# Depthwise convolutions of a second layer moved to four 64x64 tiles of TensorE, in batches with a short first one

## The chip, the cores and the metric

The kernel runs on one core of one Trainium2 chip. The metric is the device time of the whole program in microseconds; three runs of the kernel before took 15236.96 to 15238.36, median 15237.65.

## The reference

Eight images of 56x56 pixels and 256 channels, fp32, go through four residual layers, each `x = x + layer(groupnorm(x))`: layer 0 is a windowed attention with a top-k, layer 1 a diffusion with depthwise convolutions, layer 2 another windowed attention, layer 3 a 3x3 convolution. The change is in layer 1:

```python
g  = relu(bn(dwconv(h, wg)))        # two depthwise 3x3 convolutions of the same input
g1 = relu(bn(dwconv(h, wg1)))
gy, gx = sobel(h)
Dx = 1 / (gy*gy/4 + 1);  Dy = 1 / (gx*gx/4 + 1)
ux = 0.5 * (roll(g, 1, axis=2) - roll(g, -1, axis=2))
vy = 0.5 * (roll(g1, 1, axis=3) - roll(g1, -1, axis=3))
Ax, Ay, Bx, By, E = g*DT, g1*DT, Dx*DT, Dy*DT, (ux+vy)*DT
D  = 1 / (1 + 2*Bx + 2*By);  c0 = 1 - 2*Bx - 2*By
cm_x, cp_x, cm_y, cp_y = -Ax+2*Bx, Ax+2*Bx, -Ay+2*By, Ay+2*By
for _ in range(5):
    prev = h
    h  = D*(c0*h0 - 2*E*h + cm_x*roll(h,1,2) + cp_x*roll(h,-1,2) + cm_y*roll(h,1,3) + cp_y*roll(h,-1,3))
    h  = h + D*(2*DT)*fsrc
    h0 = prev
return relu(bn(h))
```

Rolls of axis 2 are along a row of pixels, rolls of axis 3 along the channels. So all five steps of a row need that row alone, and only the convolutions and the sobel filter look at the rows above and below.

## The kernel before

Channels lie on the 128 partitions, two to a partition (index `q`); the free axis holds pixels. `res` is the residual stream, `xnp` the normalised input with a border of one pixel, PSUM is one tensor `bank` of eight banks of 512 fp32. Each engine's program is written out by hand; semaphores with counted stages join them, and each engine works through its list strictly in that order. One loop over the eight images holds the four layers one after the other.

Layer 1 cuts an image into 14 chunks of four rows (448 elements per partition with both q) and runs them as a software pipeline. A turn r works on up to four chunks: the steps 3 and 4 of chunk r-1, the steps 0, 1 and 2 of chunk r, the coefficients of chunk r+1, and the sobel filter and the convolutions of chunk r+2. The turns go from -2 to 14; turns 3 to 10 are four passes of a loop of two turns, the others are written out. For one chunk:

- GpSimd makes pixel differences (L1627, L1628), VectorE the sobel values from them (L1490 to L1494), ScalarE their squares (L1077 to L1080), VectorE the denominator (L1483), ScalarE scales it (L1085), VectorE takes the reciprocal (L1499) and makes the shares (L1501, L1502, L1507); ScalarE makes from these the weights `d1`, `a0`, `cF` (L1090, L1094, L1095).
- TensorE does the two depthwise convolutions (L716, `conv`) as matmuls with diagonal matrices: nine taps, two q, two filters, 36 matmuls of 128x128 by 224 columns, in two calls per turn, one into bank 2 and one into bank 3. In fp32 a matmul is two records. ScalarE evacuates each call with two activations (L1105, scale, bias and ReLU) into one of two buffers `ax1`, `ay1`.
- `flux`: TensorE takes channel differences of `ay1` (L727), GpSimd pixel differences of `ax1` (L1646 to L1648), VectorE adds them (L1514).
- VectorE scales both (L1519, L1520) and makes the coefficients (L1530 to L1539). One of them has to be shifted by a channel: TensorE turns it (L737, `turn_coef`) and ScalarE evacuates it (L1116).
- Step k: VectorE multiplies five coefficients by h (L1551 for step 0, as two instructions, from `xnp`; L1558 for the others, from PSUM), TensorE sums the products with identity and shift matrices (`sums`, L747 to L759), ScalarE copies the sum (L1112), GpSimd makes from the copy the part with h0 (L1667, L1669). After step 4 ScalarE finishes with the last batchnorm (L1124) and GpSimd adds to `res` (L1676).

The order inside a turn, TensorE: flux of r+1, sums 0 of r, conv 0 of r+2, sums 3 of r-1, sums 1 of r, conv 1, sums 4 of r-1, turned coefficient of r+1, sums 2 of r. VectorE: denominator of r+1, step 0, sobel of r+2, step 3 of r-1, shares and flux of r+1, step 1, scaling, step 4, coefficients of r+1, step 2. ScalarE: see the order rows below. The diagonal matrices are built once per image ahead of the layer from `g_w` and `g1_w`; the batchnorm constants `bnc` once in the whole program.

## Time and profile before

| what | value |
|---|---|
| median of three runs | 15237.65 us |
| the profiled execution | 15239.04 us, span 15237.4 us |
| TensorE matmuls (PE) | 12828.3 us, 84% of the span |
| TensorE weight loads (PEld) | 8581.6 us, 56% |
| VectorE (DVE) | 9866.0 us, 65% |
| ScalarE (ACT) | 5182.7 us, 34% |
| GpSimd (POOL) | 4457.0 us, 29% |
| mean granted TensorE clock | 0.833 of full speed |
| layer 1 of the first image, from its first matmul to the first of the next layer's normalisation | 854.88 to 1442.56 us |

The shares are averages over four unlike layers and say little on one of them. A time line, in microseconds from the start of the span, has the start and length of a merged group of instructions, its engine, source line, operation, destination and source, shape, count, and in brackets the idle time of the engine before it with what ended it. A line of stretches has busy time and count for each engine. 1.00 as clock is 2.4 GHz and 0.5 is 1.2 GHz.

### The profile page before, as it was taken

How to read it: one execution, taken by the hardware profiler on the slowest of the kernel's cores; microseconds unless marked ns; L12 is line 12 of the kernel's file. 1: busy time of each engine (PE TensorE's matmuls, PEld its weight loads, DVE VectorE, ACT ScalarE, POOL GpSimd, SP SyncE). 2: the span in 40 equal slices, each digit the busy share in tenths (PEclk: the TensorE clock that was granted, in tenths of full speed). 3: DMA queues.
4: the chain of work that ended last, by engine and by line, in shares of the span. 5: the costliest groups of instructions: out<-in, count | busy, mean ns of one | idle time of the engine just before them, and what ended most of it. 6: DMA issues, size and time to landing. Idle time of an engine off the chain costs nothing. (4 is left out here: it accounts for less than half of the span.)

```text
span 15237.4 us, 267690 instructions
## 1 busy us (share of the span) xinstructions
PE 12828.3 (84%) x73504; PEld 8581.6 (56%) x73504; DVE 9866.0 (65%) x27754; ACT 5182.7 (34%) x14275; POOL 4457.0 (29%) x5717
## 2 busy tenths in 40 slices
PE   6789987898779887798877989779897798977989
PEld 3466644766447664476644766447664476644766
DVE  5976359763597536975369753697537975279752
ACT  3622236222362224622146221462214622145221
POOL 1233312333123331233312333124331243312433
PEclk8789787997879978799787997879978799777997
DMA  2100321003210032100321003210132101321013
GB/s 72 50 3 16 97 58 50 1 19 95 59 49 1 22 92 60 48 1 26 90 60 46 0 27 89 62 45 0 32 85 62 43 0 35 82 64 42 0 36 83
DMA packets 1099129, 686.69 MB, mean 45 GB/s; under 512 B 583778, under 2 KB 1041650, under 8 KB 1098354
## 3 DMA queue, kind: packets, MB, share of 16 engines
q1 hardware_dynamic: 1032818, 574.39, 14.1%
q0 software_dynamic: 65536, 103.01, 2.4%
q8 instruction: 358, 5.87, 0.2%
q14 instruction: 417, 3.42, 0.1%
HBM read 496.89 MB, written 179.85 MB: 44 GB/s over the span
## 5 line engine op out<-in xcount | busy, mean ns | idle before, releaser
L1409 DVE MATCH_REPLACE8 scratch<-scratch 128x256 f32<-128x256 f32 x6272 | 2496.5, 411 | 0.0
L1405 DVE MAX8 scratch<-scratch 128x8 f32<-128x256 f32 x6272 | 2186.2, 412 | 171.4 <-ACT scratch L1000 171.0
L1615 POOL TENSOR_TENSOR scratch<-scratch 128x256 f32<-128x256 f32 x1568 | 1138.6, 726 | 3778.1 <-ACT scratch L1008 3778.1
L611 PE MATMUL bank<-mat,scratch 128*128 128x128 f32 x3136 | 862.6, 368 | 1204.2 <-POOL scratch L1615 1063.7
L611 PEld LDWEIGHTS bank<-mat,scratch 128*128 128x128 f32 x3136 | 433.8, 177 | 1833.5 <-issue 1379.3
L637 PE MATMUL bank<-vpad,diag 128*128 (+1 forms) x2016 | 1432.4, 868 | 7.4 <-ACT scratch L935 7.4
L1558 DVE TENSOR_TENSOR scratch<-scratch,bank 128x2240 f32<-128x2240 f32 x448 | 1112.7, 2484 | 273.6 <-ACT scratch L1112 155.9
L500 POOL DMA_DIRECT2D scratch<-v_dram x2048 | 1062.3, 519 | 743.4 <-issue 343.3
L1012 ACT ACTIVATE scratch<-bank 128x256 f32<-128x256 f32 x1568 | 597.9, 381 | 1161.4 <-PE bank L611 1114.9
L835 PEld LDWEIGHTS bank<-scratch 98*128 98x128 f32 x4096 | 884.5, 328 | 166.2 <-issue 166.2
L835 PE MATMUL bank<-scratch 98*128 98x49 f32 x4096 | 924.8, 412 | 29.2 <-issue 18.5
L618 PE MATMUL bank<-scratch 128*64 128x32 f32 x12544 | 817.6, 259 | 88.1 <-ACT scratch L1012 61.5
L1242 DVE TENSOR_SCALAR scratch<-bank,bias 128x392 f32<-128x392 f32 (+1 forms) x360 | 231.4, 652 | 996.9 <-PE bank L572 985.3
L618 PEld LDWEIGHTS bank<-scratch 128*64 128x64 f32 x12544 | 634.8, 171 | 424.9 <-issue 298.1
L880 PE MATMUL bank<-vpad,w3s 128*128 (+1 forms) x4032 | 796.6, 358 | 91.8 <-ACT vpad L990 91.8
L1551 DVE TENSOR_TENSOR scratch<-scratch,xnp 128x1120 f32<-128x1120 f32 x224 | 406.0, 1852 | 699.8 <-ACT scratch L1116 699.8
L637 PEld LDWEIGHTS bank<-vpad,diag 128*128 128x128 f32 x2016 | 557.9, 299 | 497.0 <-issue 474.8
L716 PE MATMUL bank<-xnp,diag 128*128 (+1 forms) x4032 | 794.0, 356 | 40.1 <-ACT xnp L911 40.1
L716 PEld LDWEIGHTS bank<-xnp,diag 128*128 128x128 f32 x4032 | 770.9, 191 | 44.2 <-ACT xnp L911 40.8
L1112 ACT ACTIVATE scratch<-bank 128x448 f32<-128x448 f32 x336 | 182.6, 543 | 1801.3 <-PE bank L759 1801.3
L1007 ACT ACTIVATE scratch<-scratch 128x256 f32<-128x256 f32 x1568 | 784.8, 501 | 0.0
L1008 ACT ACTIVATE scratch<-scratch 128x256 f32<-128x256 f32 x1568 | 782.6, 499 | 0.0
(229 smaller groups left out, 24273.9 us busy)
## 6 DMA issues: line engine op xcount, KB each, us to landing
scratch<-k_dram SPq DMA_DIRECT2D x1568, 64.0 KB, 1.8
scratch<-v_dram SPq DMA_DIRECT2D x1568, 64.0 KB, 2.1
scratch<-v_dram POOLq DMA_DIRECT2D x2048, 49.0 KB, 2.3
scratch<-k_dram SPq DMA_DIRECT2D x1024, 49.0 KB, 2.1
diag_g<-k_dram SPq DMA_DIRECT2D x1024, 49.0 KB, 2.1
scratch<-in_x SPq DMA_DIRECT2D x63, 448.0 KB, 8.2
q_dram<-scratch SPq DMA_DIRECT2D x56, 448.0 KB, 2.5
k_dram<-scratch SPq DMA_DIRECT2D x56, 448.0 KB, 3.2
```

The costliest lines, as they stand in the source:

```text
L500: pool.dma_start(v2g[TOK2 * (t % 2):TOK2 * (t % 2) + TOK2, s, i, t // 2], v2_dram[bass.ds(ids[i * TOPK + t], 1)].rearrange("r t c -> (r t) ...
L611: t = pe.transpose(bank[:, 4, c * P:(c + 1) * P], ee[:, j, c * P:(c + 1) * P], ident)
L618: m = pe.matmul(bank[64 * a:64 * a + 64, 5 + s, j * HD:(j + 1) * HD], lhsT=pt[:, j % 2, c, a * 64:a * 64 + 64], rhs=vg[:, v, c, a * P + 32 ...
L637: m = pe.matmul(bank[:, 7, 0:BLK[0]], lhsT=diag[:, t, a, :], rhs=region_view(VP0[:, a, t // 3:t // 3 + H, t % 3:t % 3 + W], 0, row), start ...
L716: m = pe.matmul(bank[:, 2 + which, q * E1:(q + 1) * E1], lhsT=d[:, t, q, :], rhs=xnp[:, q, bass.ds(c.n * ROWS1 + t // 3, ROWS1), t % 3:t % ...
L835: m = pe.matmul(bank[:, 4 + s, (2 * a + i) * TOK2:(2 * a + i + 1) * TOK2], lhsT=v2g[0:HK2, v, i, c, a * P:(a + 1) * P], rhs=pt2[0:HK2, s, ...
L880: m = pe.matmul(bank[:, b + o, 0:CHUNK], lhsT=w3s[:, t, q, o::2], rhs=parts[k][:, q, bass.ds(8 * g + t // 3, 8), t % 3:t % 3 + W], start=n ...
L1007: act.activation(er[:, j, :], rem[:, s, j, :], ACT.Exp, bias=nmax[:, s, j:j + 1])
L1405: dve.max(best[:, s, j, 8 * k:8 * k + 8], src[:, j]).then_inc(step, 1)
L1409: dve.match_replace(rem[:, s, j], best[:, s, j, 8 * k:8 * k + 8], src[:, j], REMOVED).then_inc(step, 1)
L1558: m = dve.tensor_tensor(prod[p], coef[p], bank[:, p, 0:A1].unsqueeze(1).to_broadcast([P, TERMS, A1]), ALU.mult)
L1615: pool.tensor_tensor(ee[:, j, :], ee[:, j, :], er[:, j, :], ALU.subtract).then_inc(kept.sem, 1)
```

## The change

Layer 1 alone is changed, in five places.

- *Tiles.* A convolution batch (`conv(b)`) is one filter and one q for 2n rows: nine taps, and for each tap four matmuls on the four 64x64 tiles (row group i, column group j). Tile i, j takes the channels of row group i and puts them on the partitions of column group j; the pair with i = j does the first n rows, the other the next n, into a second bank. With n = 7 a matmul has 392 columns. `GROUPS` cuts the 56 rows into 4, 10, 14, 14 and 14, with n = 2, 5, 7, 7, 7; four batches each, 20 in all, in place of 28 calls.
- *When.* `CONVS` says in which turn a batch stands on TensorE: six in turn -2, two each in -1, 0, 1, 3 and 7, one each in 4, 5, 6 and 8, none in 2 and from 9 on. `EVACS` does it for ScalarE; its pieces are dealt over four places of the turn.
- *Evacuation.* Three activations per batch: one over all partitions for the first n rows, two of 64 partitions, which also bring the channels back to their own partitions. They write two rings of 28 rows (`adv`) in place of the pairs of buffers. The batchnorm scale moves into the filter weights, and `bias1` has the bias with its halves swapped. A new stage `coef_made` guards the ring.
- *First chunk.* In turn -2 ScalarE and VectorE do denominator, scaling, shares and weights of chunk 0 there, ahead of the evacuations; before, they stood in turn -1.
- *No loop.* All turns are written out. `rr1`, `ex1`, `d1`, `s1`, `y1` move to other places in SBUF.

```diff
+RING = 28
+GROUPS = ((0, 2), (4, 5), (14, 7), (28, 7), (42, 7))
+CONVS = {-2: (0, 1, 2, 3, 4, 5), -1: (6, 7), 0: (8, 9), 1: (10, 11), 3: (12, 13), 4: (14,), 5: (15,), 6: (16,), 7: (17, 18), 8: (19,)}
+EVACS = {-2: (0, 1, 2, 3), -1: (4, 5, 6, 7), 0: (8, 9), 1: (10, 11), 3: (12, 13), 4: (14,), 5: (15,), 6: (16,), 7: (17, 18), 8: (19,)}
...
+        def batch(b):
+
+            y, n = GROUPS[b // 4]
+            return y, n, b % 4 // 2, b % 2, {2: 0, 3: 4}.get(b, 2 + 4 * (b % 2))
+
+        def batches_for(c):
+
+            return 4 * sum(y <= c.n * ROWS1 + ROWS1 - 1 for y, _ in GROUPS)
...
         def pe_layer1(pe, img):
-            def conv(c, which):
-
+            def conv(b):
+
+                y0, n, which, q, at = batch(b)
                 d = (diag, diag_g1)[which]
-                if c.back(1):
-                    pe.wait_ge(*conv_evac.at(img, 2 * c.n + which - 1))
+                if b >= 4:
+                    pe.wait_ge(*conv_evac.at(img, b - 3 if b < 6 else b - 1))
                     pe.sem_inc(passed, 1)
-                for q in range(2):
-                    for t in range(TAPS):
-                        m = pe.matmul(bank[:, 2 + which, q * E1:(q + 1) * E1], lhsT=d[:, t, q, :],
-                                      rhs=xnp[:, q, bass.ds(c.n * ROWS1 + t // 3, ROWS1), t % 3:t % 3 + W], start=t == 0, stop=t == TAPS - 1)
+                for t in range(TAPS):
+                    for i in range(2):
+                        g = slice(64 * i, 64 * i + 64)
+                        for j in range(2):
+                            s = i ^ j
+                            y = y0 + n * s + t // 3
+                            m = pe.matmul(bank[64 * j:64 * j + 64, at + s, 0:n * W], lhsT=d[g, t, q, g], rhs=xnp[g, q, y:y + n, t % 3:t % 3 + W],
+                                          start=t == 0, stop=t == TAPS - 1)
                 m.then_inc(conv_mm.sem, 1)
...
-                if r.next(2):
-                    conv(r.next(2), 0)
+                for b in todo[0:1]:
+                    conv(b)
...
-                if r.next(2):
-                    conv(r.next(2), 1)
+                for b in todo[1:]:
+                    conv(b)
...
+            def evac_conv(b, k):
+
+                y0, n, which, q, at = batch(b)
+                act.wait_ge(*conv_mm.at(img, b + 1))
+                if y0 >= RING:
+                    act.wait_ge(*coef_made.at(img, 4 if y0 == RING else 7))
                     act.sem_inc(passed, 1)
...
+                todo = [(b, k) for b in EVACS.get(r.n, ()) for k in range(3)]
+
+                def some(k):
+                    for b, i in todo[len(todo) * k // 4:len(todo) * (k + 1) // 4]:
+                        evac_conv(b, i)
...
                 if r.next(2):
                     squares(r.next(2), p)
-                    evac_conv(r.next(2), p, 0)
-                if r.next(1):
+                if r.n == -2:
+                    scaled(r.next(2))
+                    weights(r.next(2), p)
+                some(0)
+                if r.next(1) and r.n > -1:
                     weights(r.next(1), o)
+                some(1)
                 if r.next(0):
                     copy(r.next(0), p, 1)
-                if r.next(2):
-                    evac_conv(r.next(2), p, 1)
+                some(2)
                 if r.next(-1):
                     finish(r.next(-1), o)
+                some(3)
                 if r.next(1):
                     evac_coef(r.next(1), o)
...
+            for which, w in enumerate((g_w, g1_w)):
+                for q in range(2):
+                    dve.tensor_scalar(w[:, q, :], w[:, q, :], bnc[:, which, q, 0:1], None, ALU.mult)
...
+                if r.n == -2:
+                    denominator(r.next(2), p)
+                    shares(r.next(2), p)
```

TensorE at the start of layer 1, before: L716 are the convolutions, L727 the flux of chunk 0, L737 its turned coefficient.

```order
L716 MATMUL bank<-xnp,diag 128x224 [waits diag_made2,xn_v,xn_a]
...
L716 MATMUL bank<-xnp,diag_g 128x224 x18
...
L727 MATMUL bank<-att,mat 128x224 [waits conv_evac]
...
L716 MATMUL bank<-xnp,diag 128x224 [waits conv_evac]
...
L716 MATMUL bank<-xnp,diag_g 128x224 [waits conv_evac]
...
L737 MATMUL bank<-vpad,mat 128x224 [waits cy_in]
```

The same place now; L742 are the convolutions, L753 the flux, L763 the turned coefficient.

```order
L742 MATMUL bank<-xnp,diag 64x112 [waits diag_made2,xn_a,xn_v]
...
L742 MATMUL bank<-xnp,diag_g 64x112 x72
...
L742 MATMUL bank<-xnp,diag 64x280 [waits conv_evac]
L742 MATMUL bank<-xnp,diag 64x280 x35
...
L753 MATMUL bank<-vpad,mat 128x224 [waits conv_evac]
...
L742 MATMUL bank<-xnp,diag_g 64x280 [waits conv_evac]
L742 MATMUL bank<-xnp,diag_g 64x280 x35
...
L763 MATMUL bank<-vpad,mat 128x224 [waits cy_in]
```

Two batches of 280 columns now stand ahead of the flux, each with a wait for an evacuation, and two more ahead of the turned coefficient.

ScalarE at the same place, before: squares of chunk 0, evacuations, scaled denominator of chunk 0 (L1085), then squares of chunk 1.

```order
L1080 ACTIVATE att<-att 128x448
L1105 ACTIVATE att<-bank,bnc 128x224 [waits conv_mm]
L1105 ACTIVATE att<-bank,bnc 128x224
...
L1085 ACTIVATE vpad<-vpad 128x448 [waits rp_made]
L1077 ACTIVATE att<-att 128x448 [waits sobel_made]
```

Now L1108 is the scaled denominator, L1113 the first of the weights, L1129 and L1133 the evacuations.

```order
L1103 ACTIVATE att<-att 128x448
L1108 ACTIVATE att<-att 128x448 [waits rp_made]
L1113 ACTIVATE att<-att 128x448 [waits s_made]
L1117 ACTIVATE att<-att 128x448
L1118 ACTIVATE att<-att 128x448
...
L1129 ACTIVATE vpad<-bank,bnc 128x112 [waits conv_mm]
L1133 ACTIVATE vpad<-bank,bias 64x112 [waits conv_mm] x2
```

The weights of chunk 0 moved from turn -1 to a place ahead of every evacuation.

ScalarE in the second half of turn 1, before: copy after step 1 (L1112), second evacuation, finishing of chunk 0 (L1124), turned coefficient (L1116).

```order
L1112 ACTIVATE scratch<-bank 128x448 [waits summed1]
...
L1105 ACTIVATE att<-bank,bnc 128x224 [waits ex_made,conv_mm,cy_in]
L1105 ACTIVATE att<-bank,bnc 128x224
...
L1124 ACTIVATE vpad<-bank,bnc 128x224 [waits summed0]
L1124 ACTIVATE vpad<-bank,bnc 128x224
L1116 ACTIVATE scratch<-bank 128x448 [waits cy_mm]
```

The same now, with L1142 for the copy, L1154 for the finishing and L1146 for the turned coefficient.

```order
L1142 ACTIVATE scratch<-bank 128x448 [waits summed1]
...
L1129 ACTIVATE vpad<-bank,bnc 128x392 [waits conv_mm]
...
L1154 ACTIVATE att<-bank,bnc 128x224 [waits summed0]
L1154 ACTIVATE att<-bank,bnc 128x224
L1133 ACTIVATE vpad<-bank,bias 64x392 [waits conv_mm] x2
L1146 ACTIVATE scratch<-bank 128x448 [waits cy_mm]
```

In a turn with two batches the last two pieces of the second batch stand between the finishing and the turned coefficient.

## Rows read from the trace of the kernel before

**Rows 1.** The page, costliest groups: busy, mean ns, idle before and its releaser.

```profile
L716 PE MATMUL bank<-xnp,diag 128*128 (+1 forms) x4032 | 794.0, 356 | 40.1 <-ACT xnp L911 40.1
```

**Rows 2.** Stretches: busy (count) of PE, PEld, DVE, ACT, POOL, clock, DMA.

```profile
1001.29:1040.01 38.72, 38.72 (x171) 31.33 (x171) 28.37 (x27) 8.33 (x17) 18.28 (x16) 1.00 0.00 0
1354.23:1383.32 29.09, 24.55 (x96) 16.81 (x94) 27.81 (x23) 5.00 (x10) 16.19 (x14) 1.00 0.00 1
```

**Rows 3.** Time line of VectorE, first image: the first product L1551.

```profile
964.59 4.03 DVE L1551 TENSOR_TENSOR scratch<-scratch,xnp 128x1120 f32<-128x1120 f32 x2 [8.17 <-ACT scratch L1116]
...
1354.23 3.67 DVE L1551 TENSOR_TENSOR scratch<-scratch,xnp 128x1120 f32<-128x1120 f32 x2 [6.51 <-ACT scratch L1116]
1383.32 2.55 DVE L1551 TENSOR_TENSOR scratch<-scratch,xnp 128x1120 f32<-128x1120 f32 x2
```

**Rows 4.** Time line of TensorE: convolutions, and sums after a gap.

```profile
854.88 8.24 PEld L716 LDWEIGHTS bank<-xnp,diag 128*128 128x128 f32 x36 [5.10 <-ACT xnp L911]
...
1012.24 6.81 PEld L716 LDWEIGHTS bank<-xnp,diag 128*128 128x128 f32 x36
...
1383.54 1.75 PE L747 MATMUL bank<-scratch,mat 128*128 128x448 f32 x2 [1.94 <-DVE scratch L1558]
```

**Rows 5.** Time line of TensorE where it uses tiles, layers 2 and 0.

```profile
1552.10 8.41 PE L814 MATMUL bank<-vpad,diag 32*32 32x392 f32 x306 [1.01 <-ACT scratch L935]
...
602.39 0.38 PE L611 MATMUL bank<-mat,scratch 128*128 128x128 f32 x2
602.70 0.43 PE L618 MATMUL bank<-scratch 128*64 128x32 f32 x8
```

**Rows 6.** Time line of VectorE and GpSimd: sobel in turn 3, then turn 12.

```profile
1008.78 0.62 DVE L1490 SCALAR_TENSOR_TENSOR att<-vpad 128x448 f32<-128x448 f32 x1 [1.43 <-POOLq L1637]
...
1012.77 2.47 DVE L1558 TENSOR_TENSOR scratch<-scratch,bank 128x2240 f32<-128x2240 f32 x1
...
1364.05 1.52 POOL L1667 TENSOR_TENSOR scratch<-scratch,att 128x448 f32<-128x448 f32 x1 [3.05 <-ACT scratch L1112]
1364.50 1.56 DVE L1502 SCALAR_TENSOR_TENSOR att<-att,vpad 128x448 f32<-128x448 f32 x1
...
1366.32 1.21 DVE L1507 TENSOR_TENSOR att<-att 128x448 f32<-128x448 f32 x1 [0.26 <-issue]
...
1375.83 0.39 DVE L1530 TENSOR_TENSOR vpad<-att 128x224 f32<-128x224 f32 x1
...
1380.60 0.16 DVE L1539 TENSOR_TENSOR scratch<-att 128x8 f32<-128x8 f32 x1
```

**Rows 7.** Groups of VectorE by line, 1001.29 to 1310.05, eight turns.

```profile
L1551 DVE TENSOR_TENSOR scratch<-scratch,xnp 128x1120 f32<-128x1120 f32 x16 | 31.2, 1991 | 64.9 <-ACT scratch L1116 64.9
L1490 DVE SCALAR_TENSOR_TENSOR att<-vpad 128x448 f32<-128x448 f32 x8 | 5.0, 625 | 11.4 <-POOLq L1637 11.4
L1502 DVE SCALAR_TENSOR_TENSOR att<-att,vpad 128x448 f32<-128x448 f32 x8 | 5.0, 619 | 0.0
```

**Rows 8.** Time line of VectorE and ScalarE: start of layer 1, turn 0.

```profile
862.80 1.27 DVE L1483 SCALAR_TENSOR_TENSOR vpad<-att 128x448 f32<-128x448 f32 x1 [1.75 <-ACT att L1080]
...
871.18 0.57 ACT L1085 ACTIVATE vpad<-vpad 128x448 f32<-128x448 f32 x1
...
909.67 0.63 DVE L1519 TENSOR_TENSOR att<-att 128x448 f32<-128x448 f32 x1 [5.33 <-ACT att L1090]
...
911.07 0.93 DVE L1530 TENSOR_TENSOR vpad<-att 128x224 f32<-128x224 f32 x1 [0.24 <-issue]
...
919.33 1.11 DVE L1539 TENSOR_TENSOR scratch<-att 128x8 f32<-128x8 f32 x1
```

**Rows 9.** ScalarE: end of a turn in the time line; L976 from the groups.

```profile
1040.60 0.97 ACT L1124 ACTIVATE vpad<-bank,bnc 128x224 f32<-128x224 f32 x2 [3.84 <-PE bank L759]
...
1041.45 0.54 ACT L1116 ACTIVATE scratch<-bank 128x448 f32<-128x448 f32 x1
...
L976 ACT ACTIVATE att<-bank 32x392 f32<-32x392 f32 x256 | 125.0, 488 | 239.8 <-PE bank L814 237.2
```

More of the change, by code:

```diff
@@ L726, in flux @@
                 for q in range(2):
-                    m = pe.matmul(bank[:, 4, q * E1:(q + 1) * E1], lhsT=mat[:, 4 + q, :], rhs=half(ay1[p])[:, 1 - q, :], start=True, stop=True)
+                    m = pe.matmul(bank[:, 4, q * E1:(q + 1) * E1], lhsT=mat[:, 4 + q, :], rhs=adv_rows(1, c)[:, 1 - q], start=True, stop=True)
                 m.then_inc(ey_mm.sem, 1)
@@ L782, in pe_layer1 @@
             pe.wait_ge(*diag_made[2].at(img, 1))
-            for r in range(-2, 3):
-                turn(Chunk(0, r))
-            with pe.Fori(0, 4) as i:
-                turn(Chunk(i, 3))
-                turn(Chunk(i, 4))
-            for r in range(11, CH1 + 1):
+            pe.sem_inc(passed, 1)
+            for r in range(-2, CH1 + 1):
                 turn(Chunk(0, r))
@@ L1095, in weights @@
                 act.activation(cF[p], s1, ACT.Copy, scale=-2 * DT, bias=2 * DT).then_inc(own_made.sem, 1)
-            def evac_conv(c, p, which):
-                dst = (ax1, ay1)[which]
-                act.wait_ge(*conv_mm.at(img, 2 * c.n + which + 1))
-                if c.back(2):
-                    act.wait_ge(*cy_in.at(img, c.n - 1))
-                    act.wait_ge(*ex_made.at(img, c.n - 1))
-                    act.sem_inc(passed, 1)
-                for q in range(2):
-                    m = act.activation(half(dst[p])[:, q], bank[:, 2 + which, q * E1:(q + 1) * E1], ACT.Relu,
-                                       bias=bnc[:, which, q, 1:2], scale=bnc[:, which, q, 0:1])
-                m.then_inc(conv_evac.sem, 1)
+            def evac_conv(b, k):
[3 more added lines that the diff above has]
+                    act.wait_ge(*coef_made.at(img, 4 if y0 == RING else 7))
+                    act.sem_inc(passed, 1)
+                y = (y0 + n * (k > 0)) % RING
+                if k == 0:
+                    act.activation(adv[which][:, q, y:y + n, :], bank[:, at, 0:n * W].rearrange("p (y x) -> p y x", x=W), ACT.Relu,
+                                   bias=bnc[:, which, q, 1:2])
+                else:
+                    i, j = 2 - k, k - 1
+                    m = act.activation(adv[which][64 * i:64 * i + 64, q, y:y + n, :],
+                                       bank[64 * j:64 * j + 64, at + 1, 0:n * W].rearrange("p (y x) -> p y x", x=W), ACT.Relu,
+                                       bias=bias1[64 * j:64 * j + 64, which, q:q + 1])
+                    if k == 2:
+                        m.then_inc(conv_evac.sem, 1)
             def copy(c, p, k):
@@ L1147, in turn @@
                     copy(r.next(0), p, 2)
-            for r in range(-2, 3):
-                turn(Chunk(0, r))
-            with act.Fori(0, 4) as i:
-                turn(Chunk(i, 3))
-                turn(Chunk(i, 4))
-            for r in range(11, CH1 + 1):
+            for r in range(-2, CH1 + 1):
                 turn(Chunk(0, r))
@@ L1528, in coefficients @@
                 dve.drain()
[L1529 to L1531 removed]
+                dy, ay, g, cy = grid(u1[p]), adv_rows(1, c), grid(coef[p][:, 4, :]), grid(cy_src)
+                dve.tensor_tensor(cy[:, 1], dy[:, 0], ay[:, 0], ALU.subtract)
+                dve.tensor_tensor(cy[:, 0], dy[:, 1], ay[:, 1], ALU.add)
                 dve.scalar_tensor_tensor(coef[p][:, 0, :], ex1, -1.0, d1, ALU.mult, ALU.mult).then_inc(cy_in.sem, 1)
@@ L1562, in turn @@
                 p, o = r.p, 1 - r.p
-                if r.next(1):
+                if r.next(1) and r.n > -1:
                     denominator(r.next(1), o)
@@ L1571, in turn @@
                 if r.next(1):
-                    shares(r.next(1), o)
+                    if r.n > -1:
+                        shares(r.next(1), o)
                     flux(r.next(1))
@@ L1583, in turn @@
                     step(r.next(0), p, 2)
-            for r in range(-2, 3):
-                turn(Chunk(0, r))
-            with dve.Fori(0, 4) as i:
-                turn(Chunk(i, 3))
-                turn(Chunk(i, 4))
-            for r in range(11, CH1 + 1):
+            for r in range(-2, CH1 + 1):
                 turn(Chunk(0, r))
@@ L1700, in pool_layer1 @@
             pool.drain()
-            for r in range(-2, 3):
-                turn(Chunk(0, r))
-            with pool.Fori(0, 4) as i:
-                turn(Chunk(i, 3))
-                turn(Chunk(i, 4))
-            for r in range(11, CH1 + 1):
+            for r in range(-2, CH1 + 1):
                 turn(Chunk(0, r))
```

57 lines of the change are left out of this document (32 added, 25 removed).

## Prediction

> **What bounds the kernel now.** I read the page first, then the second layer by stretches, then its engines in order of time. The page shows the line of the depthwise convolutions, L716, as two groups of 4032 matmul records; the one that it lists has 794.0 us, its twin as much [rows 1]. That is about 198 us of TensorE for each of eight images, in a kernel where no engine bounds the whole. What half of it is worth is decided inside the layer, which is a pipeline of turns, one chunk of four rows per turn. A turn with convolutions lasts 38.72 us; TensorE is busy for 38.72 of it, VectorE 28.37, GpSimd 18.28, ScalarE 8.33, at a granted clock of 1.00 [rows 2]. The first product of a chunk's coefficients with its rows (L1551; I call its start s) marks a turn: 964.59 for turn 2, 1354.23 for turn 12, 1383.32 for turn 13 [rows 3]. Ten turns in 389.64 us are 38.96 each, and before s VectorE has sat idle for some 8 us, waiting for L1116, the evacuation of the turned coefficient, whose matmul stands last in TensorE's queue. So TensorE sets the pace and VectorE is second. Turn 12, which has no convolution in either kernel, already shows the next bound: 29.09 us from s to s, VectorE busy for 27.81 of them [rows 2, 3].
>
> **What a batch costs.** Today one call is 36 records of 224 columns in 6.81 us [rows 4], 0.189 each, twice a turn: 13.62 us, 190.7 per image. A batch of the changed kernel is 36 matmuls, 72 records, of up to 392 columns on four 64x64 tiles, so 18 records per tile. At the same rate per column one is 0.189 x 392/224 = 0.331 us, and 18 are 5.96 if the tiles run side by side; 23.8 if all queue. The nearest rows are layer 2's depthwise lines, L814, on sixteen 32x32 tiles at 392 columns: 306 records in 8.41 us [rows 5], so 0.88 us for the 32 records of a tap, where two passes of one tile need 0.66. Sixteen tiles overlap; four that do no better take 9 x 0.88 = 7.9. I take 5.96, since the sixteen want a record every 27 ns and the four one every 83. For going into tiles and back I add 0.3: two L611 records of 128 columns (0.108 each) start at 602.39, and L618 on column tiles starts at 602.70, 0.1 late [rows 5]; the way back I take at twice that. So 6.25 us for 7 rows, 4.5 for 5 rows (280 columns), 1.75 for 2 rows, and per image 12, 4 and 4 of them: 100 us.
>
> The Trainium skill (TensorEngine Tiling (Array Packing), Key Properties) says that changing the tiling mode drains TensorE, and here it changes twice around a lone batch. The trace agrees with a small price, the 0.1 us ahead of L618. A drain of a whole record's latency each way would make it some 0.4 us more per batch; the sum above goes without it.
>
> **Where the gain lands.** A table puts the batches into turns -2 to 8: 6, 2, 2, 2, none, 2, 1, 1, 1, 2, 1. The rest of TensorE's turn is 38.72 - 13.62 = 25.1 us: five sums of 4.7 and two small pieces of 0.76. So TensorE has 37.6 us in turns 0, 1, 3 and 7, 31.4 in 4, 5, 6 and 8, and 25.1 in 2, 9, 10 and 11. In the last eight VectorE now bounds.
> *A turn that VectorE bounds.* Turn 12 gives 29.09. It lacks the sobel lines, 1008.78 to 1012.77, which are 4.0 us with GpSimd's interference in them, and one L1483 of 0.5: 33.6. I take 1.5 off, because in turn 12 L1502 and L1507 took 1.56 and 1.21 us beside GpSimd's L1667 [rows 6] instead of 0.62 [rows 7]; with the sobel ahead of them L1667, released by the first copy, falls under the reciprocal. That makes 32.1. From below: 38.96 less the idle time before L1551 and L1490, 64.9 and 11.4 us over eight turns [rows 7], is 29.4, if interference stays what it is. From above: the coefficients, L1530 to L1539, took 9.4 us in turn 0, from 911.07 to 920.44 [rows 8], against 4.9 in turn 12 [rows 6]; all turns like that are 36.6. I stay at 32.1, the row of a turn that VectorE did bound.
> *A turn with two batches.* From s: 4.0 us of step, four sums (18.8) and two batches (12.5) until the coefficient's sums end, then on ScalarE the two finishing activations (0.97), two batch evacuations that the order now puts ahead of L1116 (0.49 each, as L976 of the same width) and L1116 (0.54) [rows 9], with 0.5 for handovers: 38.3. ScalarE gives back nearly all that TensorE saves there.
> *Turns 2 to 11.* 8 x 32.1 + 2 x 38.3 = 333.4 against 389.6: 56.2 us gone. In turns 0 and 1, with two batches each, nothing.
> *The start.* Chunk 0's reciprocal waits today for L1085, which stands behind an evacuation until 871.18 [rows 8]. Moved ahead L1085 can go at 864.1, when L1483 ends [rows 8]; 0.6 for it, 2.9 for the reciprocal, four VectorE lines of 0.55 and the three activations of the weights end at 871.0. But the twelve short evacuations now stand behind them. TensorE has batches 0 to 3 done at 863.4 (4 x 1.75, and 1.4 for the low clock, as the first L716 group took 8.24 instead of 6.81 [rows 4]), and batch 4 waits for batch 0's bank until 871.9. From there: 4 batches of 4.5, 0.76 for the flux, 1.5 of low clock again, then the coefficient: 892.2, and s of turn 0 at 893, not 891. Turn 0 takes part of this back, as VectorE there waits 5.33 us for L1090 anyway [rows 8]; I carry 1.0. The early shares are early for nothing, since all four early 5-row batches stand ahead of the coefficient.
> *The rest.* Turn 12 keeps its length but for L1483, which no longer runs in idle time: +0.4. The waits for a free place in the ring are met a turn ahead. Unrolling removes four branches (0.4 us each, inside the 38.96). Scaling weights and biases runs once, about 1 us, left out.
>
> **Sum.** Per image -56.2 + 1.0 + 0.4 = -54.8; eight images -438 us. The profiled execution took 15239.04 us for a span of 15237.4; the median of the runs is 15237.65, 1.4 lower. 15239 - 438 = 14801; I say 14800.
>
> **Rivals.**
> *1. Interference grows.* GpSimd's 16 operations a turn then fall beside a VectorE that is never idle. Turns of 35.5 are 8 x 8 x 3.4 = 218 us more: 15020. For it turn 0's coefficients, against it turn 12. The low clock works the same way: after 1.94 us of idle time L747 ran at half speed, 1.75 us for two [rows 4], and TensorE gets such gaps; about 2 us a sum, but most of it in slack. Chance 0.15.
> The Trainium skill (SBUF — State Buffer, Who interferes with whom) says that a VectorE operation with two SBUF inputs and a GpSimd operation that reads SBUF lock each other out of a shared port. The trace agrees: L1502 grew to 1.56 us beside L1667, while L1558, one of whose inputs is in PSUM, keeps its 2.47 us next to L1669.
> *2. Interference does not grow.* 29.4 and the 0.6 wait for the first copy are turns of 30: 8 x 8 x 2.1 = 134 less, 14665. For it VectorE's 28.37 us in a full turn. Chance 0.19.
> *3. Tiles run two by two*, because two share a row group. A batch of 12.2 us then adds 48 us in the four double turns, 21 in the single ones (beyond the 0.7 us of slack) and 17 at the start: 86 - 55 = 31 per image, 15490, slower than before. It decides from about 10 us a batch. Against it stands L814, whose sixteen tiles share each row group by four [rows 5]. Chance 0.04.
> *4. It doesn't do what it says*: a wait or the fetching of the longer program keeps turns at 38 to 39, 15240. Against: a batch wants records at a third of L814's rate. Chance 0.03.
> The forecast has 0.59.
>
> **Numbers.** Turns of 31 to 34 give 14730 to 14920; toward the rivals I take 14650 to 14980. Less than 0.2% (30 us) can't be told from no change. Faster 0.15 + 0.19 + 0.59 = 0.93, same 0.03, slower 0.04.
>
> **What would show it.** Right: 72 records in about 6.1 us; s to s of 32 us in turns 4 to 6 and 9 to 11, with VectorE hardly idle and TensorE in two or three gaps; 38 in turns 3 and 7; TensorE waiting 8 us for ScalarE from about 864. Wrong: batches over 8 us; turns over 35 with L1501, L1519 and L1532 at 1.3 to 1.6 us; idle time ahead of s in turns with one batch or none.

## The result, and the profile of the changed kernel

The changed kernel takes 14880.92 us, median of four runs (14878.31 to 14891.0), against 15238.01 for the kernel before, timed beside it: ratio 0.9766, 95% interval 0.9749 to 0.9783. That is 357 us less, where the forecast was 14800, 438 less. It lies in the range; what was forecast too well is 80 us, some 10 us an image. The profiled execution took 14882.4 us for a span of 14880.4.

Four numbers of the two traces frame it. From an image's first s to the next image's it is 1893.43 us before (891.00 to 14145.0 over seven images) and 1848.56 after (897.89 to 13837.79): 44.9 less, forecast 54.8. From s of turn 0 to s of turn 13 it was 492.3 in each image; it is 442.2 in five images and 443.9 in three. So the turns give back 49.4 on the mean, and 5.0 are lost between the first convolution and s.

The first view is TensorE's time line around a batch, in turns 0 and 1 (start, length, engine, line, operation, shape, count, idle time before it and its releaser). It answers to [rows 4].

```profile
907.35 6.16 PE L742 MATMUL bank<-xnp,diag 64*64 64x392 f32 x72
913.44 1.02 PE L773 MATMUL bank<-scratch,mat 128*128 128x448 f32 x2
```

72 records in 6.16 us, and the next sum starts 6.09 after the batch. 18 records of 0.331 are 5.96: the four tiles run side by side, and going in and out costs about 0.13 and another 0.1 on the first sum behind it (1.02 instead of 0.92). A batch of seven rows was forecast at 6.25.

The second view is the stretches from s to s in the first image: turn 2, 3, 5, 7, 9, 10 and 11 (busy and count of PE, PEld, DVE, ACT, POOL, granted clock, DMA share, GB/s). They answer to [rows 2].

```profile
969.97:1002.41 32.44, 26.27 (x94) 17.51 (x95) 31.56 (x27) 6.63 (x13) 18.08 (x17) 0.95 0.00 1
1002.41:1041.91 39.50, 39.48 (x249) 23.70 (x248) 29.16 (x28) 10.02 (x19) 18.81 (x17) 1.00 0.00 1
...
1073.70:1106.21 32.51, 31.68 (x172) 20.36 (x171) 29.03 (x28) 8.38 (x16) 18.11 (x17) 1.00 0.00 1
...
1138.89:1178.28 39.39, 38.28 (x246) 23.16 (x245) 29.03 (x27) 10.14 (x19) 18.70 (x17) 1.00 0.00 1
...
1210.08:1243.61 33.53, 28.09 (x98) 18.65 (x97) 29.70 (x28) 6.63 (x13) 17.32 (x16) 0.90 0.00 0
1243.61:1277.82 34.21, 27.67 (x100) 18.17 (x99) 32.04 (x27) 6.52 (x13) 20.57 (x19) 0.95 0.00 1
1277.82:1310.17 32.35, 27.06 (x98) 17.97 (x97) 31.12 (x29) 6.51 (x13) 17.55 (x18) 0.95 0.00 0
```

There are three kinds of turn. With two batches (3, 7) TensorE is busy 39.5 and 38.3 us. With one (4, 5, 6, 8: 31.79, 32.51, 32.68, 31.80 long) it is busy all but 0.8 us, while VectorE has 3.5 us idle. With none (2, 9, 10, 11) TensorE is idle for 5.3 to 6.5 us and its clock is not full. In turns 2, 10 and 11 VectorE is idle for 0.9 to 2.2 us, so it is near its bound. Turn 9 is at neither engine's: VectorE is idle for 3.8 of its 33.53 us, and the granted clock is 0.90. The prediction put the last two kinds into one.

The third view is the time line at the start of the layer, TensorE's and then ScalarE's. It answers to [rows 4, 8].

```profile
856.81 5.07 PE L742 MATMUL bank<-xnp,diag 64*64 64x112 f32 x144 [5.11 <-ACT xnp L934]
861.69 3.64 PE L742 MATMUL bank<-xnp,diag_g 64*64 64x112 f32 x144
874.49 11.52 PE L742 MATMUL bank<-xnp,diag 64*64 64x280 f32 x144 [9.16 <-ACT vpad L1133]
885.94 1.02 PE L753 MATMUL bank<-vpad,mat 128*128 128x224 f32 x4
886.89 8.72 PE L742 MATMUL bank<-xnp,diag_g 64*64 64x280 f32 x144
895.54 1.02 PE L763 MATMUL bank<-vpad,mat 128*128 128x224 f32 x4
...
871.87 0.58 ACT L1113 ACTIVATE att<-att 128x448 f32<-128x448 f32 x1 [5.34 <-DVE att L1547]
...
873.29 0.33 ACT L1129 ACTIVATE vpad<-bank,bnc 128x112 f32<-128x112 f32 x1
873.63 0.71 ACT L1133 ACTIVATE vpad<-bank,bias 64x112 f32<-64x112 f32 x2
...
895.68 0.49 ACT L1129 ACTIVATE vpad<-bank,bnc 128x280 f32<-128x280 f32 x1 [2.75 <-PE bank L742]
896.19 0.99 ACT L1133 ACTIVATE vpad<-bank,bias 64x280 f32<-64x280 f32 x2
897.20 0.54 ACT L1146 ACTIVATE scratch<-bank 128x448 f32<-128x448 f32 x1
```

Batches 0 to 3 are done at 865.3. ScalarE, in its order, first waits 5.34 us for VectorE's shares, makes the three weights, and only at 873.3 empties the first bank. TensorE idles 9.16 us and runs its next pair of batches in 11.52 us instead of 8.72; the mean granted clock is 0.75 over the one and 1.00 over the other, so the clock had fallen to its lower level. At the end the evacuation of the turned coefficient (L763 ends at 896.56, L1146 starts at 897.20) waits 0.6 us more, behind the evacuation of batch 7. s of turn 0 stands 41.08 us behind the first convolution (897.89 less 856.81), against 36.12 before.

### The profile page after: what moved, and what is told of

Read it like the earlier page. It is cut to its first block and busy times, and to the rows that moved or that the text cites. A ratio compares the mean times of both kernels' runs of the same rounds, so it can differ in the third digit from the quotient of the medians.

```text
span 14880.4 us, 271328 instructions
## 1 busy us (share of the span) xinstructions
PE 12206.5 (82%) x76960; PEld 7470.9 (50%) x76960; DVE 9907.0 (67%) x27760; ACT 5236.6 (35%) x14307; POOL 4454.7 (30%) x5717
## 5 line engine op out<-in xcount | busy, mean ns | idle before, releaser
L1599 DVE TENSOR_TENSOR scratch<-scratch,bank 128x2240 f32<-128x2240 f32 x448 | 1112.7, 2484 | 288.2 <-ACT scratch L1142 153.6
L858 PE MATMUL bank<-scratch 98*128 98x49 f32 x4096 | 924.7, 412 | 29.2 <-issue 18.5
L639 PE MATMUL bank<-scratch 128*64 128x32 f32 x12544 | 817.0, 259 | 90.8 <-ACT scratch L1035 63.8
L773 PE MATMUL bank<-scratch,mat 128*128 128x448 f32 x1120 | 573.9, 596 | 344.7 <-DVE scratch L1599 275.8
L1142 ACT ACTIVATE scratch<-bank 128x448 f32<-128x448 f32 x336 | 182.9, 544 | 1849.2 <-PE bank L785 1849.2
L1414 DVE TENSOR_TENSOR scratch<-res,bank 128x448 f32<-128x448 f32 x112 | 64.6, 618 | 1055.2 <-PE bank L903 1055.2
```

Source lines behind the costliest of these rows:

```text
L639: m = pe.matmul(bank[64 * a:64 * a + 64, 5 + s, j * HD:(j + 1) * HD], lhsT=pt[:, j % 2, c, a * 64:a * 64 + 64], rhs=vg[:, v, c, a * P + 32 ...
L858: m = pe.matmul(bank[:, 4 + s, (2 * a + i) * TOK2:(2 * a + i + 1) * TOK2], lhsT=v2g[0:HK2, v, i, c, a * P:(a + 1) * P], rhs=pt2[0:HK2, s, ...
L1599: m = dve.tensor_tensor(prod[p], coef[p], bank[:, p, 0:A1].unsqueeze(1).to_broadcast([P, TERMS, A1]), ALU.mult)
```

## Experiments

All ran beside the kernel before (medians 15234 to 15242); differences below are against the changed kernel's 14881 unless said.

**1. Evacuations ahead of the weights.** In ScalarE's turn -2:

```diff
                 if r.n == -2:
+                    for k in range(4):
+                        some(k)
+                    todo = []
                     scaled(r.next(2))
                     weights(r.next(2), p)
```

> ScalarE empties the banks of batches 0 to 3 before it scales and weights chunk 0's shares; all else is the changed kernel. Theory (the start is lost to ScalarE's order: TensorE sits idle 9.16 us for the first L1133, and then runs batch 4 and 5 at the low clock, 11.52 us instead of 8.72): batch 4 starts at about 866 instead of 874.49, the pair takes about 8.8, s of turn 0 falls at 888 to 890 instead of 897.89, and since turns 0 and 1 are bound by TensorE all of it is kept: 8 to 10 us an image, 64 to 80 us, 14800 to 14817 after 14881. Rival A (the weights now come late, at 875 instead of 871.87, and VectorE's chain of the first coefficients takes the place of TensorE's wait): s at about 893, 14840. Rival B (the start is hidden, turn 0 grows by what s gains): 14881, no change.

Measured 14860.82, ratio 0.9754 (0.9737 to 0.977): 20 us less, less than a third of what the theory wanted. TensorE's time line there:

```profile
865.66 8.72 PE L742 MATMUL bank<-xnp,diag 64*64 64x280 f32 x144 [0.36 <-ACT vpad L1133]
...
881.30 11.54 PE L742 MATMUL bank<-xnp,diag_g 64*64 64x280 f32 x144 [5.95 <-ACT vpad L1133]
```

Batch 4 starts when it should, and the wait turns up one pair later: 5.95 us ahead of batch 6, and the low clock with it. Batch 6 wants batch 4's bank; ScalarE empties that only behind the squares of chunk 1, which wait for VectorE's sobel (L1533 to L1537 in that kernel, ending at 877.9), and VectorE does the sobel of chunk 1 behind the shares of chunk 0. Neither the theory nor its two rivals had this: the early shares block on two engines. Rival B had a part of the outcome: s of turn 0 comes 2.7 us earlier (38.4 behind the first convolution), and turn 0 grows by 1.4, to 32.05.

**2. Shares back in turn -1.** On ScalarE `scaled` and `weights`, on VectorE `denominator` and `shares` of chunk 0 return to turn -1:

```diff
-                if r.next(1) and r.n > -1:
+                if r.next(1):
                     denominator(r.next(1), o)
...
-                if r.n == -2:
-                    denominator(r.next(2), p)
-                    shares(r.next(2), p)
```

> Chunk 0's denominator, reciprocal and weights go back to turn -1, where the kernel before has them; batches, tiles and order of the rest are the changed kernel's. Theory (the early shares bring nothing, they only stand in front of the evacuations): TensorE's wait after batch 3 falls to 0 to 1 us, s of turn 0 at 888 to 890 as with the evacuations moved ahead, 14800 to 14820. Rival (the shares are what the coefficients wait for, so making them early pays): weights stand behind batch 4's evacuation, VectorE starts the coefficients some 5 us later than with the evacuations moved ahead, s at 894 or later, 14850 or more.

Measured 14778.06, ratio 0.9702 (0.9686 to 0.9718): 103 us less, more than the theory gave. TensorE:

```profile
864.24 8.72 PE L742 MATMUL bank<-xnp,diag 64*64 64x280 f32 x144 [0.38 <-ACT vpad L1133]
...
873.85 8.72 PE L742 MATMUL bank<-xnp,diag_g 64*64 64x280 f32 x144
```

Both pairs run at the full clock, with a gap of 0.38 us ahead of the first; s of turn 0 (884.86) is 29.53 us behind the first convolution (855.33). Against 41.08 that is 11.6 an image, 92 us of the 103. So "first chunk's shares made ahead of the evacuations" costs 103 us by itself, and the rest of the change gains 460.

**3. One batch from turn 3 to turn 2.** `CONVS` with `2: (12,), 3: (13,)` in place of `3: (12, 13)`; `EVACS` as it was.

> Batch 12 of the convolutions goes from turn 3 to turn 2 on TensorE, its evacuation stays in turn 3: turn 2 has one batch instead of none and turn 3 one instead of two. Theory (a turn with one batch is bound by TensorE at 31.8 to 32.7, one with none by VectorE at 32.4, one with two by TensorE at 39.5): turns 2 and 3 together take 64 to 65 us instead of 71.9, 56 to 63 us in all, 14818 to 14825. Rival (what sets turn 3 is ScalarE's evacuations of two batches ahead of the coefficient's, which stay): turn 2 at 32.4 and turn 3 at 38 to 39, 0 to 12 us in all, 14870 to 14881.

Measured 14806.86, ratio 0.9724 (0.9708 to 0.9741): 74 us less. Turns 2 and 3:

```profile
968.97:999.92 30.95, 30.23 (x167) 19.54 (x167) 28.37 (x27) 6.63 (x13) 16.64 (x16) 1.00 0.00 1
999.92:1032.80 32.88, 32.05 (x172) 20.45 (x171) 30.40 (x27) 10.02 (x19) 20.29 (x18) 1.00 0.00 0
```

63.8 together instead of 71.9. Turn 2 got a batch and became 1.5 us *shorter*: VectorE's busy time fell from 31.56 to 28.37, and the clock is 1.00. Of turn 2, VectorE and GpSimd:

```profile
987.21 0.62 DVE L1560 TENSOR_TENSOR vpad<-vpad,att 128x448 f32<-128x448 f32 x1
...
989.06 1.07 POOL L1698 TENSOR_TENSOR scratch<-att,xnp 128x448 f32<-128x448 f32 x1 [2.01 <-PE bank L785]
```

In the changed kernel L1560 and L1561 lie beside GpSimd's L1698 and L1700 in this turn and take 1.33 and 1.55 us instead of 0.62 each. Here L1698 waits for the sum behind the new batch, and the two are over before it starts. With L1578 (0.17 instead of 1.11) and L1523 (0.62 instead of 1.33) that is the whole fall of VectorE's busy time. ScalarE has the same six evacuations in turn 3 and they cost nothing, so the rival falls. Turns 2 and 3 make 65 us of the 74. The rest lies in later turns, which differ from image to image: turns 10 and 11 take 67.2 us together in five images and 64.7 in three, against 66.6 and 67.0 in the changed kernel.

**4. Filling the empty turns.** In turns 2, 9, 10, 11, ahead of the second sum:

```diff
+                if r.n in (2, 9, 10, 11):
+                    conv(19, 5)
                 if r.next(0):
                     sums(r.next(0), p, 1)
```

> In turns 2, 9, 10 and 11, which have no batch, TensorE repeats five of nine taps of batch 19 (40 records, about 3.4 us, nothing reads them) ahead of the second sum, where it waits 2.95 us for VectorE today and then runs the sum at half speed (7.4 us instead of 4.7). Theory A (the low clock after that wait lengthens these turns): granted clock 1.00 in them, the sum at 4.7, turns at 30 to 31 instead of 32.4, 33.5, 34.2 and 32.4, 6 to 10 us an image, 50 to 80 us, 14800 to 14830. Theory B (VectorE bounds them: it is busy 31.6, 29.7, 32.0 and 31.1 us beside GpSimd's work, whatever TensorE does): clock 1.00 but the same lengths within 0.5 us, 14865 to 14895.

Measured 14861.26, ratio 0.9753 (0.9737 to 0.977): 20 us less. Turns 2 and 10:

```profile
970.00:1002.60 32.60, 28.22 (x136) 18.12 (x135) 31.66 (x27) 6.63 (x13) 19.20 (x18) 1.00 0.00 1
...
1243.50:1275.60 32.10, 29.23 (x139) 18.82 (x138) 31.36 (x28) 6.51 (x13) 18.34 (x17) 1.00 0.00 1
```

The clock is 1.00 in all four, and three of them (32.6, 33.4 and 32.5 in turns 2, 9 and 11) are as long as without the filling; only turn 10 lost 2.1. VectorE is busy all but some 1 us of them. Theory B holds for most of it. In turn 9 the limit changed: VectorE's busy time rose from 29.70 to 32.51 us at the same length, so VectorE's work did not hold that turn before, and holds it now.

**5. Tiles alone undone.** On ScalarE the evacuations of the second bank no longer swap the halves.

```diff
-                    for i in range(2):
-                        g = slice(64 * i, 64 * i + 64)
-                        for j in range(2):
-                            s = i ^ j
-                            ...
+                    for s in range(2):
+                        y = y0 + n * s + t // 3
+                        m = pe.matmul(bank[:, at + s, 0:n * W], lhsT=d[:, t, q, :], rhs=xnp[:, q, y:y + n, t % 3:t % 3 + W],
```

> The batches stay, in the same turns and with the same evacuations, but each tap is two 128x128 matmuls instead of four 64x64 ones: tiles alone are undone. Worked from 0.189 us for 224 columns: 0.331 for 392, so 36 records and 11.9 us a batch instead of 6.16; 8.5 instead of 4.3 for five rows. Theory (TensorE sets every turn that has a batch, and tiles are the whole gain): turns with one batch 37 to 38 us instead of 32, with two 50 to 51 instead of 39.4, those with none unchanged at 32 to 34; turns 2 to 11 then take about 386 us instead of 340, turns 0 and 1 some 23 more together, the start 17 more: 86 us an image, about 15570, slower than the kernel before. Rival (batching saves something by itself, by fewer starts and stops and by fuller turns): at or below 15240.

Measured 15468.56, ratio 1.0152 (1.0135 to 1.0169): 588 us more than with tiles, and slower than the kernel before. One batch:

```profile
937.81 12.02 PE L739 MATMUL bank<-xnp,diag 128*128 128x392 f32 x36
```

Turns with one batch are 37.0 to 37.2 us (forecast 37 to 38), with two 49.6 and 50.5, empty ones 32.3 to 33.7. Turns 2 to 11 are 380.8, not 386, and turns 0 and 1 16 longer, not 23, which is most of the 100 us by which the expectation was too high. So the batching and the new order without tiles lose 230 us, and tiles gain all that is gained.

**6. GpSimd's work taken out**, by cutting its source, rest and join operations to 8 or 16 columns:

```diff
-                pool.tensor_tensor(h, h, a0[p], ALU.mult)
+                pool.tensor_tensor(h[:, 0:8], h[:, 0:8], a0[p][:, 0:8], ALU.mult)
```

> GpSimd's source, rest and join operations of layer 1 (L1694 to L1716) touch 8 or 16 columns instead of 448, with all their waits and signals kept; part of the computation is left out. VectorE's own work and TensorE's are unchanged. Theory (two bounds: turns without a batch are bound by VectorE with 3 to 4 us of GpSimd's interference in them, turns with one or two batches by TensorE): turns 2, 9, 10, 11 fall from 32.4, 33.5, 34.2, 32.4 to 27.5 to 29.5; turns with one batch stay at 31.3 to 32.5, with two at 38.5 to 39.4; 16 to 22 us an image, 14700 to 14750. Rival A (the prediction's: VectorE bounds all eight turns): the one-batch turns fall below 30 too, 14600 or less. Rival B (the low clock of TensorE's gaps is what sets the empty turns): they stay above 31, 14850.

Measured 14685.76, ratio 0.9639 (0.9623 to 0.9655): 195 us less. Turn 2, a one-batch turn (5), and turns 9 and 11:

```profile
963.79:993.29 29.50, 26.06 (x94) 17.51 (x94) 25.61 (x27) 6.62 (x13) 7.23 (x16) 0.94 0.00 1
...
1063.49:1095.09 31.60, 31.60 (x171) 20.27 (x170) 26.27 (x27) 8.37 (x16) 8.94 (x17) 1.00 0.00 1
...
1196.39:1228.09 31.70, 28.02 (x97) 18.56 (x96) 26.22 (x27) 6.62 (x13) 8.04 (x17) 0.89 0.00 1
...
1259.19:1290.89 31.70, 27.48 (x100) 18.37 (x99) 26.96 (x27) 6.51 (x13) 9.24 (x19) 0.95 0.00 1
```

The one-batch turn has 2.8 us less of VectorE in it and is 0.9 shorter, which leaves TensorE busy for all of it: TensorE bounds it. Rival A, the prediction's view, falls. Turn 2 falls as expected. But turns 9 to 11, with 3.5 to 5.1 us less of VectorE's busy time, take 31.1 to 31.7 where 27.5 to 29.5 was expected: something else holds them nearly as high, and the clock is 0.89 to 0.95. Of 24.4 us an image the four turns give 8.7 on the mean (8.5 in this one); the rest is 4.6 in turns 0 and 1, 4.2 in turn 12, 3.3 in the four one-batch turns, 1.2 in turns 3 and 7 and 2.4 behind s of turn 13.

**7. Both**, experiments 4 and 6 in one kernel.

> GpSimd's source, rest and join operations cut to 8 or 16 columns (part of the computation is left out) and, in the same kernel, five taps of batch 19 repeated ahead of the second sum in turns 2, 9, 10 and 11. Apart they gave 196 us (turns 29.5, 31.7, 31.1, 31.7) and 20 us (32.6, 33.4, 32.1, 32.5). Theory (two things hold an empty turn near 32 us, VectorE's stretched operations and TensorE's slow sum, and each hides the other): together these turns fall to 27.5 to 29.5, some 8 to 14 us an image beyond the kernel without GpSimd's work, 14575 to 14620 after 14686. Rival (they only add: 14686 less 20 for the filling): 14655 to 14675.

Measured 14641.92, ratio 0.9608 (0.9592 to 0.9624), between the two expectations: 44 us less than without GpSimd's work, where the filling alone gave 20. Turns 9 and 10:

```profile
1201.90:1231.10 29.20, 28.47 (x138) 18.68 (x137) 26.26 (x27) 6.34 (x13) 8.54 (x16) 1.00 0.00 1
1231.10:1261.00 29.90, 29.14 (x139) 18.98 (x139) 26.86 (x27) 6.49 (x14) 9.11 (x17) 1.00 0.01 1
```

28.3, 29.2, 29.9 and 30.5 in turns 2, 9, 10, 11: 14.6 us less than in the changed kernel, while 1.9 (filling) and 8.5 (GpSimd) add up to 10.4. So the two do hide each other, by 4.2 us an image. The filling is itself now part of TensorE's 27.8 to 29.2 busy us, so the floor is not shown.

**8. The two gains together** (2 and 3).

> Both edits that helped alone: chunk 0's shares back in turn -1 (103 us alone) and batch 12 moved from turn 3 to turn 2 (74 us alone). Theory (one concerns the start, the other turns 2 and 3, and they meet nowhere): 177 us together, 14704, range 14690 to 14725. Rival (the gain of the start is partly carried into turn 2, where VectorE bounds and can't pass it on): 14740 or more.

Measured 14721.94, ratio 0.9664 (0.9647 to 0.968): 159 us of 177. The start is kept (29.5 us to s), and turns 2 and 3 are (31.0, 32.9). Turns 2 to 11 keep both gains too: 8.9 us an image less than in the changed kernel, where the two edits alone gave 0.3 and 8.5. What is missing is elsewhere. In the traces turn 12 is 1.2 us an image longer than the sum of the two would have it, and the rest lies behind s of turn 13. There the edits touch nothing, and the stretch to the next image's first convolution takes 1359.6 to 1366.7 us in these traces, from image to image.

**9. The coefficient ahead of the last evacuations**, with 8 as its base: `evac_coef` stands before `some(3)` from turn 0 on.

> As the kernel with late shares and batch 12 moved, and from turn 0 on ScalarE evacuates the turned coefficient (L1146) ahead of the turn's last batch pieces instead of behind them. Theory (VectorE waits 2.1 us for L1146 ahead of s in the one-batch turns and TensorE then waits 0.83 for VectorE's first product; s comes 0.6 us earlier with one batch and 1.2 with two): up to 0.5 us a one-batch turn and 1.1 a two-batch one are saved, some 4 to 5 us an image, 30 to 40 us less than without the edit, 14660 to 14675. Rival (TensorE's wait falls but the copy behind the batch pieces comes late, and GpSimd and the third sum with it): no change or up to 20 us slower, 14700 to 14725.

Measured 14699.76, ratio 0.9652 (0.9636 to 0.9668): 22 us less than without. ScalarE in turn 7, of the changed kernel and of this one:

```profile
1175.31 0.97 ACT L1154 ACTIVATE att<-bank,bnc 128x224 f32<-128x224 f32 x2 [4.30 <-PE bank L785]
1176.30 1.18 ACT L1133 ACTIVATE vpad<-bank,bias 64x392 f32<-64x392 f32 x2
1177.51 0.55 ACT L1146 ACTIVATE scratch<-bank 128x448 f32<-128x448 f32 x1
```
```profile
1154.42 0.96 ACT L1154 ACTIVATE att<-bank,bnc 128x224 f32<-128x224 f32 x2 [4.30 <-PE bank L785]
1155.28 0.54 ACT L1146 ACTIVATE scratch<-bank 128x448 f32<-128x448 f32 x1
1155.84 1.18 ACT L1133 ACTIVATE vpad<-bank,bias 64x392 f32<-64x392 f32 x2
```

L1146 starts 0.86 us behind the start of L1154 instead of 2.20, and turn 7 is 38.6 instead of 39.4; turn 1 is 40.2 instead of 41.4. Turns with one batch show next to nothing as a sum: some lose 0.6 to 1.0 (turns 3, 5, 6), others grow by 0.6 (turn 8) and 1.4 (turn 2). The size was overrated.

**10. Batch 10 into turn 0, one batch in each of turns 2 to 8** (`conv(10)` behind `turn_coef` in turn 0; `1: (11, 12), 2: (13,)`, 14 in the second place of turn 3, and so on, the evacuations of 14 to 17 moved with them; 9 as base), and **11.** the same with turns 9 to 11 filled.

> Late shares and early coefficient evacuation kept; batch 10 goes from turn 1 into the end of turn 0, behind the turned coefficient's matmul and ahead of the third sum, where TensorE waits 2.8 us for VectorE and then runs at half speed; batches 11 and 12 in turn 1, and one batch in each of turns 2 to 8. Theory (TensorE bounds these turns, so its work sums up whatever turn it stands in, and only the wait and the slow stretch of turn 0 and the extra of two-batch turns go): turn 0 grows by 1 to 4, turn 1 falls from 40.2 to 38.5 to 40, turn 7 from 38.6 to 32, turn 2 stays; against 14700 with the two-batch turn 7, 30 to 60 us less, 14640 to 14670. Rival (batch 10 delays the third sum, and with it VectorE's step of turn 1, by all of its 6.2 us): 14690 to 14740.

> The kernel with batch 10 in turn 0 and one batch in each of turns 2 to 8, and five taps of batch 19 repeated in turns 9, 10 and 11. Theory (VectorE with GpSimd's interference bounds the empty turns, and the low clock adds 1 to 2 us in one of them): 10 to 25 us less than without the filling. Rival (the filling costs as much as it gives): within 10 us of it.

Measured 14721.32 (0.9661, 0.9645 to 0.9677) and 14723.6 (0.9662, 0.9646 to 0.9678). Both theories fall. The totals lie where the rivals had them. 11's rival holds; 10's had batch 10 delay VectorE's step of turn 1 by all of its 6.2 us, and turns 0 and 1 together grew by 1.6. Turns 0, 1 and 3 of the first:

```profile
886.23:917.03 30.80, 28.25 (x227) 14.81 (x229) 26.18 (x26) 8.50 (x16) 15.59 (x16) 0.94 0.00 1
917.03:958.83 41.80, 41.80 (x282) 24.70 (x275) 27.03 (x29) 9.14 (x18) 11.44 (x10) 1.00 0.01 1
...
991.10:1029.50 38.40, 33.75 (x172) 20.80 (x171) 31.69 (x28) 8.92 (x18) 18.14 (x16) 0.96 0.00 1
```

Turn 0 takes the batch for nothing (30.8), part of it runs over into turn 1. Turn 3 is the loss (38.4, against 31.9 in 9): batch 14 stands in its second place, so TensorE meets two gaps before it (1.66 and 2.96 us), and the clock falls. The filling, worth 20 us on the changed kernel, is worth nothing here: turns 9 and 10 stay at 33.5 and 32.1, turn 11 loses 0.7 and turn 12 gains 1.3. Why turn 12 grows is not shown.

**12. Only batch 10 moved**: 9 as base, `conv(10)` in turn 0, `1: (11,)`.

> Late shares, batch 12 in turn 2, early coefficient evacuation, and batch 10 at the end of turn 0, so that turn 1 has only batch 11 and one two-batch turn (7) is left. In the kernel with one batch in each of turns 2 to 8 turn 0 took batch 10 without growing (30.8) and turn 1, with two batches, had 41.8 of 41.8 us of TensorE's work. Theory (turn 1 is TensorE's work and nothing else, so it loses the batch's whole 6.16 us there): turn 1 at 35.6 to 36.5 instead of 40.2, all others as with late shares, batch 12 moved and the early coefficient: 3.7 to 4.6 us an image, 30 to 37 us less than 14700, 14660 to 14672. Rival (VectorE's stretched coefficients or ScalarE's evacuation of batch 10 hold turn 1): turn 1 at 38 or more, 14685 or more.

Measured 14668.8 (five runs, 14662.42 to 14678.09), ratio 0.9625 (0.9612 to 0.9639): 31 us less than 9, as the theory said (turn 1 is 0.1 below its range). Turn 1:

```profile
918.07:953.59 35.52, 35.52 (x210) 22.16 (x203) 27.06 (x29) 9.16 (x18) 11.47 (x10) 1.00 0.00 1
```

This version is 212 us faster than the changed kernel and 573 faster than the one before, with nothing left out.

## Why the prediction was right, and where it was not

- *The batch*, 6.25 us: 6.16. Five rows, 4.5: 4.36 (half of 8.72). Two rows, 1.75: 1.82 at the full clock. The rival of tiles two by two is gone; experiment 5 shows what it would have been, 12.02 us a batch and slower than before.
- *Turns 2, 4 to 6 and 8 to 11 bounded by VectorE at 32.1*: their mean is 32.66, and the reason was wrong for half of them. TensorE's work in a one-batch turn was counted in the prediction itself as 31.4 us; it was held to have slack of 0.7, but the turn is that work (31.0 to 31.8 busy) and the 0.8 us for which the first sum waits for VectorE's first product. Experiment 6 shows it: with 2.8 us less of VectorE's work these turns lose 0.7 to 0.9 and no more. A sign that the prediction had named for being wrong did show: VectorE is idle 2.1 to 2.3 us ahead of s behind one-batch turns, waiting for L1146. That the number came so near is in part luck: TensorE's 31.4 and VectorE's 32.1 lay so close that the wrong engine gave nearly the right length.
- *Interference* (rival 1) did grow, in the empty turns only: VectorE is busy 29.7 to 32.0 us there, against 28.4 to 29.0 in one-batch turns and 28.37 in [rows 2]. Turn 10 of the changed kernel, VectorE and then GpSimd:

```profile
1261.00 2.48 DVE L1599 TENSOR_TENSOR scratch<-scratch,bank 128x2240 f32<-128x2240 f32 x1
1263.40 1.34 DVE L1560 TENSOR_TENSOR vpad<-vpad,att 128x448 f32<-128x448 f32 x1
1264.66 1.55 DVE L1561 TENSOR_TENSOR vpad<-vpad,att 128x448 f32<-128x448 f32 x1
...
1262.17 1.06 POOL L1694 TENSOR_TENSOR att<-att,xnp 128x448 f32<-128x448 f32 x1 [5.33 <-ACT att L1118]
1263.19 1.07 POOL L1698 TENSOR_TENSOR scratch<-att,xnp 128x448 f32<-128x448 f32 x1
1264.40 1.32 POOL L1700 TENSOR_TENSOR scratch<-scratch,att 128x448 f32<-128x448 f32 x1
```

  Beside L1698 and L1700 two products take 1.34 and 1.55 us instead of 0.62; L1599, with one input in PSUM, keeps its 2.48 beside L1694. In a one-batch turn (5) L1698 starts 3.1 us behind L1694, waiting for a sum (L785), and the same two products take 0.62 each:

```profile
1092.59 0.62 DVE L1560 TENSOR_TENSOR vpad<-vpad,att 128x448 f32<-128x448 f32 x1
...
1091.36 1.06 POOL L1694 TENSOR_TENSOR att<-att,xnp 128x448 f32<-128x448 f32 x1 [5.03 <-ACT att L1118]
1094.43 1.07 POOL L1698 TENSOR_TENSOR scratch<-att,xnp 128x448 f32<-128x448 f32 x1 [2.01 <-PE bank L785]
```

  The Trainium skill (SBUF — State Buffer, Who interferes with whom) describes such an exclusive lock of a port that VectorE and GpSimd share; these rows agree with it.
- *The low clock* was put "most of it in slack". Turn 9 of the changed kernel, the second sum, and the same line where the clock is full:

```profile
1229.20 1.83 PE L773 MATMUL bank<-scratch,mat 128*128 128x448 f32 x2 [2.95 <-DVE scratch L1599]
1230.82 1.68 PE L774 MATMUL bank<-scratch,mat 128*128 128x440 f32 x2
...
1236.95 0.92 PE L773 MATMUL bank<-scratch,mat 128*128 128x448 f32 x2
```

  Experiments 4 and 7 price what filling the gaps gives back: 20 us while VectorE's stretching covers it, 44 without.
- *Turns with two batches*, 38.3: 39.4 and 39.5. The chain was counted to the coefficient through 0.5 of handovers and two half evacuations. Measured in turn 7, TensorE alone is busy 38.3, and 1.1 is its wait for the first product. The prediction had counted 37.6. In turn 3 it has no wait and is busy for all 39.5, as more of the last sum of turn 2 is still to be done when s falls: the flux (L753) starts 3.8 us behind s there, and 2.6 in turn 7. The evacuations ahead of L1146 are 1.18 in one pair, not 0.49 each; with L1146 ahead of them (experiment 9) turn 7 loses 0.8 and is all TensorE's work, 38.6. So ScalarE's order was worth 0.8 us there, and TensorE's own work sets the rest.
- *Turns 2 to 11*: 333.4 forecast, 340.2 measured. 6.8 of the 10 us an image.
- *The start*: forecast s of turn 0 two later than before and 1.0 of it carried on. Measured from the first convolution it is 4.96 later, s of turn 2 still 3.45. The three more are 0.7 until batch 4 starts (17.68 us behind the first convolution, forecast 17.0; the weights end later and a two-row evacuation takes 1.05 us, not 0.9); 0.8 in batches 4 to 7, where 2.8 for the low clock instead of 1.5 outweighs the shorter batches; and 1.5 from the end of batch 7 to s, 2.3 us where the sum had 0.8: 0.6 of that is batch 7's evacuation, for which it had no term, and the rest is L763 and L1146 themselves, 1.02 and 0.54 in the rows. "The early shares are early for nothing" was too kind: they cost 103 us (experiment 2).
- *Turn 12*: +0.85 instead of +0.4, and in three of eight images turns 10 to 12 are 1.7 longer together. *Turns 0 and 1*, nothing: right (72.1 after, 73.6 before, the 1.5 being what turn 0 took back).
- *Sum per image*: 2.4 at the start, 6.8 in turns 2 to 11, 0.45 in turn 12, 0.6 for the longer images, less 0.4 behind s of turn 13: 9.9, which is 54.8 less 44.9.

What stays open: why turns 10 to 12 take two or three different lengths in images that have the same work, why the stretch behind s of turn 13 does, and what the floor of an empty turn is with neither interference nor filling.
